# Polynomials on GpSimd in the first stage, three pairs ahead, and a reordered second stage

## The chip, the cores and the metric

The kernel runs on one core of one Trainium2 chip. The metric is the device time of one execution in microseconds (us). Five engines work beside each other and meet through semaphores: TensorE (PE, matrix products and transposes), VectorE (DVE), ScalarE (ACT), GpSimd (POOL) and SyncE (SP, which here issues nearly all DMAs).

## The reference

The input x is 128 sequences of 64 channels and 1024 times, float32. Two residual layers follow one another:

```python
# layer 0: a small network over the channels of each sequence, its first weights chosen by a session id
h   = gelu(einsum('bct,bch->bht', x * cmask, W_sess[ids]) + b_sess[ids])   # 64 -> 128
x   = x + (einsum('bht,hs->bst', h, W2) + b2) * tmask                      # 128 -> 64
# layer 1: a causal convolution over time, one kernel of 1024 taps per channel
dt, A = exp(log_dt), -exp(log_A_real) + 1j * A_imag
Ct  = C * (exp(A * dt) - 1) / A
K   = 2 * einsum('hn,hnl->hl', Ct, exp(A * dt * arange(1024))).real        # 64 modes n per channel h
x   = x + (causal_conv(x, K) + x * D) * mask
```

## The kernel before, in words

**First stage** (`stage1` on every engine, the helpers at lines 728 to 961 and 1102 to 1152). It takes 64 pairs of sequences p; the 64 channels of both sequences of a pair fill the 128 partitions. For each pair ACT scales x and rounds it to float16 (`split_hi`, L734), DVE computes the remainder in float16 (`split_lo`, L928), PE makes the hidden layer with float16 products of these halves (`hidden`, L1111 and L1113), ACT applies gelu to each of the two sequences (L748), PE makes the output layer in float32 (`output`, L1123) and DVE adds it to x (`add_mlp`, L938). SP then stores the pair to a scratch in DRAM and loads a later pair. PE's order is: hidden(p), output(p-1). The constant `AHEAD` says how many pairs ahead the split of x is made: after the gelu of pair p, ACT splits pair p+AHEAD, and DVE does the remainder of pair p+AHEAD and then the add of pair p. The split tile `xs` has `NS` = 4 slots. From pair `SHARE_PAIR` = 40 on, every second first half is made by DVE (L919) instead of ACT.

Beside this POOL makes the tables of the convolution from the parameters. It works one operation after the other (`link`: each one waits for the one before). It forms the real and imaginary exponents (`tab_re`, `tab_im`, 128x320 each), which ACT turns into an exponential and two sines after pair 7 (`TRIG_PAIR` = 8, L782 to L787; DVE makes two reciprocals there); POOL then multiplies powers into `near` and `far` tables, and combines the far tables with the coefficients into `far_u` (the semaphore `s_gmat` counts when it is there) and `far_v`. At pair `K_PAIR` = 40, behind hidden(40), PE makes the first 256 taps of each kernel from `far_u` (`kernel_products`, L1134); behind the gelu of the first sequence, ACT copies them out (L739), and PE waits for this copy before output(39). Two pairs later SP turns these taps through DRAM (`turn_kernel`), POOL adds the direct term and rounds to `k_hi`, DVE computes `k_lo` at `SPLIT_PAIR` = 46 (L911), SP stores both, and from `TOEP_PAIR` = 54 on SP loads the Toeplitz tables of channels 0 to 3 (`load_toeplitz`), one at each of four pairs.

**Second stage** (`step2` on every engine). It takes 64 channels h. A channel is 4 chunks of 256 times; each chunk has an own product (L1228, a Toeplitz product within the chunk, 6 matmuls), and what earlier chunks carry over goes through a state of 128 modes. Three states are made one after the other: `take_in` (L1205) brings a chunk into the state, and from the second on L1210 adds the turned state before. ACT and DVE take each state out of PSUM as two float16 halves (`split_state`, L807 and L989). `carried` (L1237) multiplies a state into the next chunk. Beside this PE turns the next channel (`turn`, L1167) and its table (`turn_gen`, L1187), which ACT and DVE split (`split_u`, L796 and L968; `split_in`, L802 and L976). The finished rows are scaled by ACT (`unscale`, L812), and DVE copies them into the output tile (`finish`, L999), which SP stores. POOL makes the tables of a channel two channels ahead (`make_tables`, L505 to L510). PE's order within a channel is: take_in 0, turn of the next channel's first half, own 0, take_in 1, turn_gen and the other half of the turn, own 1, take_in 2, own 2 and 3, carried 1 to 3.

Between the stages ACT issues four row copies by DMA (`copy_last_rows`, L768), `turn_first` (L1178) turns channel 0, and DVE makes the mask of the convolution (L1034).

## Time and profile before

| what | value |
|---|---|
| time, median of 3 runs | 597.56 us (597.05 to 599.54) |
| the profiled execution, its own time | 596.74 us |
| its span, from the first to the last instruction | 594.7 us |
| mean granted clock of TensorE | 0.986 |
| busy over the span: PE, DVE, ACT, POOL | 573.5, 444.9, 400.9, 434.0 us |
| first stage: first hidden product to last add | 11.5 to 237.55 us |
| second stage: from there to the end | 237.55 to 594.7 us |

Busy time of an engine is the sum of its instructions' times. A matmul's time reaches until its result is there, and the next one is issued earlier, so the distance between two starts says more than a duration. A granted clock of 1.00 is 2.4 GHz and one of 0.50 is 1.2 GHz.

### The profile page before, as it was taken

What the parts mean: (1) busy time and instruction counts of PE and PEld (TensorE: products, weight loads), DVE (VectorE), ACT (ScalarE), POOL (GpSimd) and SP (SyncE); (2) the same over time, 40 slices, a digit from 0 to 9 for tenths busy, and PEclk for the clock granted to TensorE, in tenths of its full rate; (3) what the DMA queues carried; (4) which work ended last, traced back from release to release, by engine and by line L of the source; (5) the groups of instructions that cost most, each with busy time, mean ns of one, the idle gap of its engine ahead of it and who ended that gap; (6) DMA issues with size and microseconds to landing.
All of it is one profiled execution on the core that took longest, in us unless ns stands there. A gap on an engine that the chain in (4) does not pass through costs nothing.

```text
span 594.7 us, 17024 instructions
## 1 busy us (share of the span) xinstructions
PE 573.5 (96%) x5760; PEld 404.2 (68%) x5760; DVE 444.9 (75%) x809; ACT 400.9 (67%) x703; POOL 434.0 (73%) x538
## 2 busy tenths in 40 slices
PE   6988999999998999999999999999999999999996
PEld 4222323232332232899999999999999999999995
DVE  5774888978899897567766776677667766776674
ACT  3998999999786876455665566556655665566554
POOL 3839999999968000478877887788878887887780
PEclk9997999999999999799999999999999999999998
DMA  6997999999979999857777888777877887777743
GB/s 183 347 303 246 314 317 326 311 326 324 335 222 320 309 288 318 245 157 207 234 215 222 210 230 217 220 206 234 215 218 206 235 218 212 208 234 212 225 102 143
DMA packets 63634, 145.93 MB, mean 245 GB/s; under 512 B 9435, under 2 KB 30694, under 8 KB 63590
## 3 DMA queue, kind: packets, MB, share of 16 engines
q1 hardware_dynamic: 62646, 143.69, 80.6%
q10 hardware_dynamic: 944, 1.68, 0.9%
q8 instruction: 25, 0.41, 0.3%
q14 instruction: 19, 0.16, 0.1%
HBM read 75.90 MB, written 67.27 MB: 241 GB/s over the span
## 4 chain that ended last, share of the span: by engine, by line
PE 87%; ACT 5%; DVE 3%; issue 2%; DMA 1%; ACTq 0%; DVEq 0%
PE psum L1228 21%; PE psum L1123 15%; PE psum L1111 12%; PE psum L1205 11%; PE psum L1237 10%; PE psum L1167 9%; PE psum L1210 4%; ACT hid L748 2%; PE psum L1187 2%; ACT xs L734 2%; DVE xs L928 1%; DVE xt L938 1%; DMA ws_raw<-in_L_cond_W_sess_dram 1%; PE psum L1113 1%; DVE k_lo L911 0%
## 5 line engine op out<-in xcount | busy, mean ns | idle before, releaser
L1228 PE MATMUL psum<-toep,xs 128*128 128x256 f16 (+1 forms) x1536 | 159.0, 247 | 0.0
L748 ACT ACTIVATE hid<-psum,bias_all 128x1024 f32<-128x1024 f32 x128 | 135.7, 1111 | 30.9 <-PE psum L1113 26.8
L807 ACT ACTIVATE state<-psum 128x128 f16<-128x128 f32 x192 | 53.2, 277 | 145.0 <-PE psum L1205 129.0
L1228 PEld LDWEIGHTS psum<-toep,xs 128*128 128x128 f16 x1536 | 132.0, 98 | 10.6
L1123 PE MATMUL psum<-hid,w_sb 128*64 128x512 f32 x512 | 125.3, 610 | 1.0 <-ACT k_raw L739 0.5
L968 DVE SCALAR_TENSOR_TENSOR xs<-psum,xs 128x512 f16<-128x512 f32 x128 | 88.4, 691 | 44.8 <-ACT xs L796 44.8
L928 DVE SCALAR_TENSOR_TENSOR xs<-xt,channel_scale,xs 128x1024 f16<-128x1024 f32 x64 | 89.1, 1392 | 33.9 <-ACT xs L734 33.4
L505 POOL TENSOR_TENSOR gen<-far_u,near_c 128x512 f32 (+2 forms) x66 | 69.0, 1046 | 53.9 <-issue 48.9
L1111 PE MATMUL psum<-xs,w_tab 64*128 64x512 f16 x384 | 96.3, 385 | 8.8 <-ACT hid L748 6.5
L1205 PE MATMUL psum<-xs,in_tab 128*128 128x128 f16 x1152 | 96.3, 220 | 1.3 <-DVE xs L968 1.0
L1113 PE MATMUL psum<-xs,w_second 64*128 64x512 f16 x384 | 96.3, 386 | 0.0
L938 DVE SCALAR_TENSOR_TENSOR xt<-psum,b_col,xt 128x512 f32<-128x512 f32 x128 | 90.5, 741 | 6.7 <-PE psum L1123 6.0
L999 DVE COPY_PREDICATED xt<-iota_t,psum 128x512 f32<-128x512 int32 x128 | 94.3, 737 | 0.8 <-ACT psum L812 0.8
L989 DVE SCALAR_TENSOR_TENSOR state<-psum,state 128x128 f16<-128x128 f32 x192 | 54.6, 284 | 52.8 <-ACT state L807 52.8
L1111 PEld LDWEIGHTS psum<-xs,w_tab 64*128 x384 | 31.6, 95 | 91.4 <-issue 62.3
L506 POOL TENSOR_TENSOR gen<-gen,gen_t 128x512 f32<-128x512 f32 (+1 forms) x66 | 83.1, 1261 | 5.0
L505 POOL TENSOR_TENSOR turn_tab<-turn_hl,ident 128x256 f16<-128x256 f16 x64 | 40.2, 629 | 52.5 <-PE psum L1237 52.5
L1205 PEld LDWEIGHTS psum<-xs,in_tab 128*128 128x128 f16 x1152 | 75.5, 98 | 2.9 <-issue 1.5
L1167 PE MATMUL psum<-ident,xt 128*128 128x128 f32 x504 | 76.9, 276 | 0.0
L796 ACT ACTIVATE xs<-psum 128x512 f16<-128x512 f32 x128 | 75.5, 590 | 1.6 <-PE psum L1167 1.2
L812 ACT ACTIVATE psum<-psum 128x512 f32<-128x512 f32 x128 | 75.8, 592 | 1.1 <-PE psum L1237 1.0
L1123 PEld LDWEIGHTS psum<-hid,w_sb 128*64 128x64 f32 x512 | 31.3, 137 | 65.9 <-issue 63.6
(157 smaller groups left out, 761.7 us busy)
## 6 DMA issues: line engine op xcount, KB each, us to landing
xt<-in_x_dram SPq DMA_DIRECT2D x64, 512.0 KB, 5.8
x_scratch<-xt SPq DMA_DIRECT2D x128, 256.0 KB, 4.3
out_dram<-xt SPq DMA_DIRECT2D x63, 512.0 KB, 3.0
xt<-x_scratch SPq DMA_DIRECT2D x59, 512.0 KB, 5.4
toep<-k_halves SPq DMA_DIRECT2D x64, 128.0 KB, 5.9
w_second<-w_tab SPq DMA_DIRECT2D x64, 32.0 KB, 5.0
xt<-x_scratch ACTq DMA_DIRECT2D x3, 448.0 KB, 6.4
xt<-x_scratch SPq DMA_DIRECT2D x2, 448.0 KB, 6.1
```

What stands on the lines that cost most here:

```text
L505: mul = lambda o, a, b: nc.gpsimd.tensor_tensor(o, a, b, ALU.mult)
L748: nc.scalar.activation(hid[:, p % 2, j, :], flat(hid_banks(p, j)), ACT.Gelu, bias=bias_all[:, 2 * p + j:2 * p + j + 1], scale=UNSCALE).the ...
L928: V.scalar_tensor_tensor(out=xs[:, p % NS, 1, :], in0=xt[:, p % XS, :], scalar=channel_scale[:, p:p + 1], in1=xs[:, p % NS, 0, :], op0=ALU ...
L938: V.scalar_tensor_tensor(out=xt[:, s, cols], in0=mlp_banks[:, half, :], scalar=b2_col[:, 0:1], in1=xt[:, s, cols], op0=ALU.add, op1=ALU.ad ...
L968: V.scalar_tensor_tensor(out=u_lo[:, s % 2, blocks, :].rearrange("p k b -> p (k b)"), in0=turn_bank(q), scalar=SCALE, in1=u_hi[:, s % 2, b ...
L999: V.copy_predicated(xt[:, XO + s % NX, cols], mask[:, cols].bitcast(I32), backwards).then_inc(out_ready, 1)
L1111: M(hid_banks(p, 0)[:, bank, :], w_flat[:, bass.ds(at + weight * HID, HID)], xs[0:H, p % NS, half, cols], start=n == 0, stop=n == 2)
L1113: ins = M(hid_banks(p, 1)[:, bank, :], w_second[H:P, p % NW, weight, :], xs[H:P, p % NS, half, cols], start=n == 0, stop=n == 2)
L1123: ins = M(mlp_banks[j * H:(j + 1) * H, bank, :], w2_sb[:], hid[:, p % 2, j, bank * HALF:(bank + 1) * HALF], start=True, stop=True)
L1167: ins = nc.tensor.transpose(turn_bank(q)[:, b * P:(b + 1) * P], xt[:, XO + s, k * P:(k + 1) * P], ident[:])
L1205: ins = M(state_bank(c), in_tab[:, s % 2, table, b, :], u_halves[half][:, s % 2, PER * c + b, :], start=b == 0 and n == 0, stop=c == 0 and ...
L1228: M(y[:, 0:CHUNK - b * P], u_halves[u][:, s % 2, PER * c + b, :], toep[:, s % NT, half, b * P:CHUNK], start=c % 2 == 0 and b == 0 and n == ...
```

## The change

- `AHEAD` goes from 2 to 3.
- The exponential and the two sines of the exponent tables leave ACT and are made by POOL as polynomials; ACT keeps the Tanh. POOL also makes `k_lo`, which DVE made.
- `K_PAIR`, `SPLIT_PAIR` and `TOEP_PAIR` go from 40, 46 and 54 to 48, 56 and 59; the turn of the taps through DRAM is split in two pieces of SP's program; two Toeplitz tables are loaded at pairs 59 and 60, and the other two after the channel loads 5 and 6 at the start of the second stage. ACT's first load of rows moves from pair 59 to pair 60.
- In the second stage `state` gets two buffers. PE's order becomes: take_in 0 of channel h, carried 1 to 3 of channel h-1, take_in 1, the whole turn and turn_gen of the next channel, take_in 2, all own products of h. ACT and DVE follow: both `unscale` stand ahead of `split_state(1)`, and `split_out` and one `finish` stand between `split_state(0)` and `split_state(1)`. The first channel's turn begins when the first half of the last add is there, ahead of turn_gen.

```diff
-    AHEAD = 2
+    AHEAD = 3
-        state = sb("state", [P, CHUNKS - 1, 2, B], F16)
+        state = sb("state", [P, 2, CHUNKS - 1, 2, B], F16)
-        K_PAIR = 40
-        SPLIT_PAIR = 46
-        TOEP_PAIR = 54
+        K_PAIR = 48
+        SPLIT_PAIR = 56
+        TOEP_PAIR = 59
...
# SP, stage1
                     if p == K_PAIR + 2:
-                        turn_kernel()
+                        store_turned()
+                    if p == K_PAIR + 4:
+                        load_turned()
...
-                    if p == SPLIT_PAIR:
+                    if p == SPLIT_PAIR + 1:
                         store_kernel()
-                    if TOEP_PAIR <= p < TOEP_PAIR + NT:
+                    if TOEP_PAIR <= p < TOEP_PAIR + 2:
...
# POOL
-            nc.gpsimd.tensor_scalar(tab_im[:], tab_im[:], PI_BELOW, -PI_BELOW, ALU.min, ALU.max).then_inc(s_tables, 1)
+            link(nc.gpsimd.tensor_scalar(tab_im[:], tab_im[:], PI_BELOW, -PI_BELOW, ALU.min, ALU.max))
+            def polynomial(o, a, factors):
+                link(line(o, a, factors[0], factors[1]))
+                for c in factors[2:]:
+                    link(mul(o, o, a))
+                    link(shifted(o, o, c, 1.0))
+            turns = outer[:].rearrange("p h x -> p (h x)")[:, 0:5 * H].rearrange("p (k h) -> p k h", h=H)
+            link(mul(tab_k[:], tab_im[:], tab_im[:]))
+            polynomial(tab_c[:], tab_k[:], TWICE_SIN_HALF)      # 5 factors
+            link(mul(tab_c[:], tab_c[:], tab_im[:]))
+            polynomial(turns, tab_k[:], COS_HALF)               # 6 factors
+            link(mul(tab_im[:], tab_c[:], turns))
+            link(nc.gpsimd.tensor_scalar(tab_re[:], tab_re[:], LOWEST, 0.0, ALU.max, ALU.min))
+            link(line(tab_k[:], tab_re[:], 1.0 / math.log(2.0), MAGIC))
+            link(shifted(tab_k[:], tab_k[:], -MAGIC, 1.0))
+            for part in LN2_PARTS:                              # 2 parts
+                link(scaled(turns, tab_k[:], -part))
+                link(add(tab_re[:], tab_re[:], turns))
+            polynomial(turns, tab_re[:], [1.0 / math.factorial(n) for n in range(7, -1, -1)])
+            link(shifted(tab_re[:].bitcast(I32), tab_k[:], 127.0, float(1 << 23)))
+            link(mul(tab_re[:], turns, tab_re[:]))
...
-            pool.wait_ge(s_trig, 4)
...
-            scaled(k_hi[:], k_rows[:], SCALE).then_inc(s_ksplit, 1)
+            link(scaled(k_rows[:], k_rows[:], SCALE))
+            link(scaled(k_hi[:], k_rows[:], 1.0))
+            sub(k_lo[:], k_rows[:], k_hi[:]).then_inc(s_ksplit, 1)
...
# ACT
-            act.wait_ge(s_tables, 1)
-            nc.scalar.activation(tab_re[:], tab_re[:], ACT.Exp).then_inc(s_trig, 1)
-            nc.scalar.activation(tab_c[:], tab_im[:], ACT.Sin, scale=0.5).then_inc(s_trig, 1)
-            act.wait_ge(s_trig, 3)
-            nc.scalar.activation(tab_im[:], tab_im[:], ACT.Sin).then_inc(s_trig, 1)
...
# PE, step2
                     take_in(i, s, 0)
+                    if begun:
+                        for c in range(1, CHUNKS):
+                            carried(i * NX + s - 1, s - 1, c)
+                    take_in(i, s, 1)
                     if more:
                         turn(i + over, slot, 0, False)
-                    own(i, s, 0, first)
-                    take_in(i, s, 1)
-                    if more:
                         turn_gen(i + over, slot)
                         turn(i + over, slot, 1, False)
-                    own(i, s, 1, first)
                     take_in(i, s, 2)
-                    own(i, s, 2, first)
-                    own(i, s, 3, first)
-                    for c in range(1, CHUNKS):
-                        carried(i, s, c)
+                    own(i, s, first)
```

## Rows read from the trace of the kernel before

**Rows 1.** The page: the chain that ended last, shares of the span by engine.

```profile
PE 87%; ACT 5%; DVE 3%; issue 2%; DMA 1%; ACTq 0%; DVEq 0%
```

**Rows 2.** Busy time by stretch: window, length, PE, PEld, DVE, ACT, POOL, PEclk, DMA.

```profile
300.00:400.00 100.00, 100.00 (x1242) 95.19 (x1241) 73.07 (x169) 58.86 (x149) 81.61 (x93) 1.00 0.81 219
```

**Rows 3.** Timeline of PE, first stage: start, us, line, tiles, count.

```profile
38.66 0.39 PE L1111 MATMUL psum<-xs,w_tab 64*128 64x512 f16 x1
...
49.73 3.23 PE L1123 MATMUL psum<-hid,w_sb 128*64 128x512 f32 x8
...
54.28 1.94 PE L1123 MATMUL psum<-hid,w_sb 128*64 128x512 f32 x8
...
149.96 1.94 PE L1123 MATMUL psum<-hid,w_sb 128*64 128x512 f32 x8
153.23 1.23 PE L1134 MATMUL psum<-emat,far_u 128*16 128x16 f32 x128
```

**Rows 4.** Timeline around the functions on ACT.

```profile
47.05 0.60 PE L1111 MATMUL psum<-xs,w_tab 64*128 64x512 f16 x1 [5.05 <-ACT hid L748]
```

**Rows 5.** Timeline of POOL, the exponent tables and the wait behind them.

```profile
29.00 0.46 POOL L548 TENSOR_SCALAR tab_k<-tab_k 128x320 f32<-128x320 f32 x1
29.54 0.86 POOL L506 TENSOR_TENSOR tab_im<-tab_im,tab_k 128x320 f32<-128x320 f32 x1
30.49 1.51 POOL L510 TENSOR_SCALAR tab_k<-tab_k 128x320 f32<-128x320 f32 x1
...
44.54 0.24 POOL L510 TENSOR_SCALAR small<-tab_im 128x64 f32<-128x64 f32 x1 [9.42 <-ACT tab_im L787]
```

**Rows 6.** Timeline of POOL beside DVE, late in the first stage.

```profile
164.75 0.32 POOL L510 TENSOR_SCALAR turn_c<-tab_im,is_top 128x64 f32<-128x64 f32 x1
...
164.93 1.28 DVE L928 SCALAR_TENSOR_TENSOR xs<-xt,channel_scale,xs 128x1024 f16<-128x1024 f32 x1 [0.54 <-ACT xs L734]
165.04 1.36 POOL L510 TENSOR_SCALAR turn_t<-tab_c,is_bottom 128x64 f32<-128x64 f32 x1
...
167.18 0.30 POOL L510 TENSOR_SCALAR turn_c<-turn_c 128x128 f32<-128x128 f32 x1
167.51 0.74 DVE L919 TENSOR_SCALAR xs<-xt,channel_scale 128x1024 f16<-128x1024 f32 x1
167.56 1.04 POOL L510 TENSOR_SCALAR turn_hl<-turn_c 128x128 f16<-128x128 f32 x1
```

**Rows 7.** Timeline of POOL: the last four parts of far_u.

```profile
140.01 3.78 POOL L506 TENSOR_TENSOR far_u<-far_u,outer 128x256 f32<-128x256 f32 x4
```

**Rows 8.** Timeline of PE and DVE around k_lo.

```profile
177.37 2.19 DVE L911 SCALAR_TENSOR_TENSOR k_lo<-k_rows,k_hi 64x256 f16<-64x256 f32 x1
177.94 1.94 PE L1123 MATMUL psum<-hid,w_sb 128*64 128x512 f32 x8
...
193.19 1.94 PE L1123 MATMUL psum<-hid,w_sb 128*64 128x512 f32 x8
```

**Rows 9.** Timeline of one channel of the second stage, PE's own rows and the split of a state.

```profile
400.83 0.50 PE L1205 MATMUL psum<-xs,in_tab 128*128 128x128 f16 x6
401.16 0.61 PE L1167 MATMUL psum<-ident,xt 128*128 128x128 f32 x4
...
401.67 0.29 DVE L989 SCALAR_TENSOR_TENSOR state<-psum,state 128x128 f16<-128x128 f32 x1 [0.79 <-ACT state L807]
...
405.25 1.15 PE L1237 MATMUL psum<-out_tab,state 128*128 128x256 f16 x9
406.24 0.28 PE L1205 MATMUL psum<-xs,in_tab 128*128 128x128 f16 x2
```

**Rows 10.** Timeline of the first and of the last channel.

```profile
241.79 1.64 DVE L1034 TENSOR_SCALAR iota_t<-iota_t,len_f 128x1024 f32<-128x1024 f32 x1
...
243.47 0.29 DVE L989 SCALAR_TENSOR_TENSOR state<-psum,state 128x128 f16<-128x128 f32 x1
...
586.98 0.49 PE L1205 MATMUL psum<-xs,in_tab 128*128 128x128 f16 x6 [0.29 <-DVE state L989]
```

More of the change, by code:

```diff
@@ L474, in _ @@
                 load_channel(h, h)
+                if h - PARTED < NT - 2:
+                    load_toeplitz(h - PARTED + 2, h - PARTED + 2)
             stage2_step(0, True, False)
@@ L803, in split_in, with split_state @@
                                      scale=SCALE).then_inc(in_hi_done, 1)
-            def split_state(h, c):
+            def split_state(h, s, c):
                 act.wait_ge(state_made, 3 * h + c + 1)
-                nc.scalar.activation(state[:, c, 0, :], state_bank(c), ACT.Copy,
+                nc.scalar.activation(state[:, s % 2, c, 0, :], state_bank(c), ACT.Copy,
                                      scale=S_SCALE * UNSCALE).then_inc(state_hi_done, 1)
@@ L1006, in step2 @@
                     begun = not (first and s == 0)
-                    split_state(h, 0)
-                    if more:
-                        split_u(i + over, slot, 0)
-                    split_state(h, 1)
-                    if more:
-                        split_in(i + over, slot)
+                    split_state(h, s, 0)
+                    split_out(i, s)
                     if first and s == 1:
@@ L1016, in step2 @@
                         finish(h - 1, s - 1, 1)
-                    if more:
-                        split_u(i + over, slot, 1)
-                    split_state(h, 2)
+                    split_state(h, s, 1)
                     if begun:
@@ L1022, in step2 @@
                     if more:
-                        split_out(i + over, slot)
+                        split_u(i + over, slot, 0)
+                        split_in(i + over, slot)
+                        split_u(i + over, slot, 1)
+                    split_state(h, s, 2)
             def stage2():
@@ L1209, in take_in @@
                     for n, (table, half) in enumerate(TERMS):
-                        ins = M(state_bank(c), turn_tab[:, s % 2, table, :], state[:, c - 1, half, :],
+                        ins = M(state_bank(c), turn_tab[:, s % 2, table, :], state[:, s % 2, c - 1, half, :],
                                 start=False, stop=n == 2)
@@ L1217, in chunk_of_y, with own, carried @@
                 return y_bank(s, 1 - c // 2)[:, at:at + CHUNK]
-            def own(i, s, c, first):
+            def own(i, s, first):
                 h = i * NX + s
-                if c == 0:
-                    pe.wait_ge(t_loaded[s % NT], 16 * (i * (NX // NT) + s // NT + 1))
-                    if not (first and s < 2):
-                        pe.wait_ge(out_ready, 2 * h - 2)
-                y = chunk_of_y(s, c)
-                for b in range(PER):
-                    for n, (half, u) in enumerate(TERMS):
-                        M(y[:, 0:CHUNK - b * P], u_halves[u][:, s % 2, PER * c + b, :], toep[:, s % NT, half, b * P:CHUNK],
-                          start=c % 2 == 0 and b == 0 and n == 0, stop=False)
-            def carried(i, s, c):
-                h = i * NX + s
+                pe.wait_ge(t_loaded[s % NT], 16 * (i * (NX // NT) + s // NT + 1))
+                if not (first and s < 2):
+                    pe.wait_ge(out_ready, 2 * h - 2)
+                for c in range(CHUNKS):
+                    y = chunk_of_y(s, c)
+                    for b in range(PER):
+                        for n, (half, u) in enumerate(TERMS):
+                            M(y[:, 0:CHUNK - b * P], u_halves[u][:, s % 2, PER * c + b, :], toep[:, s % NT, half, b * P:CHUNK],
+                              start=c % 2 == 0 and b == 0 and n == 0, stop=False)
+            def carried(h, s, c):
                 if c == 1:
@@ L1236, in carried @@
                 for n, (half, u) in enumerate(TERMS):
-                    ins = M(chunk_of_y(s, c), state[:, c - 1, u, :], out_tab[:, s % 2, half, :],
+                    ins = M(chunk_of_y(s, c), state[:, s % 2, c - 1, u, :], out_tab[:, s % 2, half, :],
                             start=False, stop=c % 2 == 1 and n == 2)
@@ L1245, in step2 @@
                     more = not (last and over)
+                    begun = not (first and s == 0)
                     take_in(i, s, 0)
+                    if begun:
+                        for c in range(1, CHUNKS):
+                            carried(i * NX + s - 1, s - 1, c)
+                    take_in(i, s, 1)
                     if more:
                         turn(i + over, slot, 0, False)
[L1249 to L1251 removed]
                         turn_gen(i + over, slot)
                         turn(i + over, slot, 1, False)
[L1254 removed]
                     take_in(i, s, 2)
[L1256 to L1259 removed]
+                    own(i, s, first)
+            pe.wait_ge(x1_ready, 2 * PAIRS - 1)
+            turn_first(0)
+            turn_gen(0, 0)
             pe.wait_ge(x1_ready, 2 * PAIRS)
[L1262 to L1263 removed]
             turn_first(1)
@@ L1268, in _ @@
             step2(CSTEPS - 1, False, True)
+            for c in range(1, CHUNKS):
+                carried(H - 1, NX - 1, c)
 _INS = ['x', 'itok_B_0_7', 'itok_B_2182_4065', 'itok_B_78_3631', '_lenS', 'L0_cond_W_sess', 'L0_cond_b_sess',
```

51 lines of the change are left out of this document (22 added, 29 removed).

## The prediction

> **What bounds the kernel now.** I read the chain that ended last first: 87% of it is PE [rows 1]. Then the busy times by stretch: in the middle of the second stage PE is busy for all of 100 us at full clock [rows 2], and one channel, from one first product to the next, lasts 406.24 - 400.83 = 5.41 us [rows 9]. Every matmul there starts as soon as the one before lets it: the six products of 400.83 take 0.33 us, 0.055 each, and the nine carried ones from 405.25 to 406.24 0.11 each [rows 9]. That is the number of columns at 2.4 GHz, so an order of PE's work can't make a channel shorter unless it takes a wait away, and there is none. The first stage I read by the distance between the starts of the output products. From 54.28 to 149.96 there are 29 pairs, 3.30 us each [rows 3]; the undisturbed pairs among them are 3.27. What is more than 3.27 a pair is what the change can win in the first stage: (a) after pair 8 PE stands for 5.05 us, for ACT's functions [rows 4]; (b) small delays; (c) a disturbance around `k_lo` [rows 8]. The timeline of POOL is read last, as POOL gets the work.
>
> **The change part by part.** All of it against the profiled execution's 596.74 us; its median is 597.56, 0.82 more, which is added at the end.
>
> *Functions off ACT.* hidden(8) starts at 38.66 and output(9) at 54.28 [rows 3]. Undisturbed, output(9) would start two pairs and 1.40 us (hidden's own time) behind hidden(8): 38.66 + 2 x 3.27 + 1.40 = 46.60. The difference, 54.28 - 46.60 = 7.7 us, goes. It holds the 5.05 us of standing and the matmuls at half clock behind it, which show as 3.23 us for eight output products where 1.94 is usual [rows 3]. The Tanh stays, a small operation with no table load ahead of it; PE has about 0.5 us of room there. Term: -7.7, bounds -5.05 and -7.7.
>
> *Three pairs ahead.* Of 29 pairs at 3.30 where 3.27 is possible, 29 x 0.03 = 0.9 us are delays by a late remainder of DVE; with a whole pair more of room these go. Term: -0.9, bounds 0 and -0.9. The first pairs are no later: the third split falls into time in which ACT waits for the first hidden products. What stands behind the longer queue of DVE is the add, which must be done before the next output product.
>
> *k_lo moved to POOL.* DVE spends 2.19 us on it [rows 8]. From 177.94 to 193.19 there are four pairs, 15.25 us where 4 x 3.27 = 13.08 are possible: 2.2 us lost. Not all goes, because POOL now works longer beside DVE, which also has half of the first halves by then. I take -1.5, bounds 0 and -2.2. POOL's three operations instead of one cost about 1 us, beside PE.
>
> *The polynomials, and when `far_u` is there.* Counting from the diff, POOL gets 19 operations on two tensors and 22 on one, of 128x320. Start to start these are 30.49 - 29.54 = 0.95 and 29.54 - 29.00 = 0.54 [rows 5]: 18.1 + 11.9 = 30 us. Against this the wait of 9.4 for ACT goes [rows 5]. But POOL does not run freely: each remainder of DVE (L928, one a pair) stops it. An operation of 0.32 us takes 1.36 where DVE's starts at 164.93 [rows 6], and the one of 30.49 takes 1.51 where 0.46 is usual [rows 5]: 1.0 us lost a pair, of 3.27. DVE's own first halves (L919) stop it too: 1.04 for 0.30 at 167.56 [rows 6]; I take 0.5 each. `far_u` is there at 140.01 + 3.78 = 143.8 now [rows 7]. After the change, some 14 more pairs pass beside a working POOL, and 5 of DVE's first halves: 143.8 - 9.4 + 30 + 14 x 1.0 + 5 x 0.5 = 180.9 us. Bounds: 174 (two-tensor operations at 0.85, 0.8 lost a pair, nothing for first halves) and 183 (0.74 for each first half, 1.1 a pair).
>
> By the Trainium skill, "SBUF — State Buffer", section "Who interferes with whom", a DVE instruction with two SBUF inputs and a GpSimd instruction share a port pair that one of them holds for the whole instruction. By that the loss would be DVE's 1.28 us a pair and 0.74 a first half: 14 x 0.28 + 5 x 0.24, another 5 us later. The trace has the stop, at 1.0 us instead of 1.28.
>
> *The wait at K_PAIR = 48.* hidden(48) starts 40 pairs after hidden(8): 38.66 + 40 x 3.27 = 169.5, and ends at 170.9. Then `kernel_products` waits for `far_u`, and output(47), the add of pair 47 and the copy to DRAM are queued behind it; ACT waits in the copy of the taps, ahead of its second gelu. So PE stands from 170.9 to 180.9: +10.0, bounds +3 and +12. Before, the same wait had 9 us of room (143.8 against 153.2 [rows 3, 7]). After so long a stand the clock is at half, as after the 5.05 us. The products of the taps, 1.23 us [rows 3], would take 1.2 more, and the eight output products behind them 3.23 instead of 1.94, 1.3 more: +2.5, bounds 0 and +4. What follows is not late: the taps are turned about pair 52, `k_lo` is ready around 208, SP stores it at pair 57, and the tables of channels 0 and 1 are ready some 15 us before the second stage.
>
> *The second stage.* The same matmuls, so 5.41 us a channel stay. One change from float16 to float32 products less in each channel is worth some 0.006 us, -0.4 in all, bounds 0 and -0.4. The cover of the states gets thinner: a state is split 0.8 us after its last product (401.16 to 401.96 [rows 9]). take_in 2 needs the second state; between them stand ten transposes, 1.1 us, where `own(1)` and transposes stood, 1.2. But ACT does two `unscale` first, and the second can begin only 0.2 us behind the last carried product; it leaves ACT free just as the state is ready. Room: 0.15 to 0.3 us. I take no wait, bound +0.3 us x 62 = +19.
>
> *The seam and the end.* At the first channel there is no carried product to cover the first state, and DVE's mask (1.64 us) stands ahead of its split, which comes at 243.47 [rows 10]. PE would stand about 0.6 us; the earlier turn gives 0.2 back, since ACT's row copies hold it anyway: +0.4, bounds -0.5 and +2. At the last channel there are no transposes: take_in 2 follows take_in 1 at once and stands 0.9 us where it stood 0.29 [rows 10]: +0.6.
>
> Sum: -7.7 - 0.9 - 1.5 + 10.0 + 2.5 - 0.4 + 0.4 + 0.6 = +3.0, 599.8 in the profiled execution; with 0.82 it is 600.6 us. The likeliest case stands at the edge of what can be told from no change (0.5%, 3.0 us).
>
> **The rivals.** *POOL is in time* (not slower). If the loss beside DVE is smaller in chains of small operations, or the polynomials overlap more, `far_u` comes by 171 and the wait has no price: 600.6 - 12.5 = 588.1. It decides from 10 us less of POOL's work, and of 37 us added that is more than a quarter. For it: the same gate had 9 us of room. Against it: the loss of 1 us shows at every pair in the rows. *The state hand-over becomes a wait* in every channel of the second stage: 0.2 us over its room gives 62 x 0.2 = +12, 613. Against it: ACT's and DVE's durations, 0.28 each, leave room. *A shorter wait than I take*, 4 to 6 us with less at half clock: 593 to 596. This lies between.
>
> **How the numbers follow.** The long wait at pair 48 has 0.65, half of it over +3 and half within; POOL in time or nearly so 0.25; the hand-over 0.06; the rest 0.04. That gives slower 0.40, same 0.32, faster 0.28. The range reaches from POOL in time to the upper bound of the wait: 588 to 604.5; the likeliest case alone is 597 to 604.5.
>
> **What would show it.** Right: no standing after pair 8; one standing of PE behind hidden(48), released by POOL's `far_u`, with half clock behind it; channels of 5.41 us; 0.9 us at the last take_in 2. Wrong: `far_u` before 171, or a PE in the second stage that waits for `state` in each channel.

## The result, and the profile after

The changed kernel takes 601.42 us (median of 20 runs, 598.74 to 603.39) against 598.44 us of the kernel before in 20 runs beside it: ratio 1.0051, 95% interval 1.0038 to 1.0064, so 0.5% slower. The profiled execution has 599.66 us against 596.74 and a span of 597.6 us against 594.7, that is +2.9 us; its mean granted clock is 0.983. The breakdown below is of this one execution of each kernel.

The chain that ended last, page of the changed kernel, shares by engine:

```profile
PE 64%; POOL 27%; DVE 4%; issue 2%; DMA 1%; SPq 1%; ACT 1%; ACTq 0%; DVEq 0%; POOLq 0%
```

Before it was PE 87% and POOL in none of the shares [rows 1]. Now the chain runs through POOL's table operations until `far_u`, which is 27% of the span, and only from there along PE. The sum of PE's work has not changed (572.9 us busy against 573.5).

Timeline of the changed kernel, around pair 48 (start, us, engine, line, operation, count, the idle time before it and its releaser):

```profile
170.32 0.39 PE L1129 MATMUL psum<-xs,w_tab 64*128 64x512 f16 x1
...
177.19 2.78 POOL L518 TENSOR_TENSOR far_u<-far_u,outer 128x256 f32<-128x256 f32 x4
180.02 1.41 PE L1152 MATMUL psum<-emat,far_u 128*16 128x16 f32 x128 [8.23 <-POOL far_u L518]
181.92 3.32 PE L1141 MATMUL psum<-hid,w_sb 128*64 128x512 f32 x8 [0.49 <-ACT k_raw L777]
```

hidden(48) starts at 170.32. `far_u` is there at 179.97, and PE has stood 8.2 us by then. The eight output products behind it take 3.32 us where 1.94 is usual. This is the picture of [rows 3, 4] again, 130 us later: the stand after pair 8 is gone, and there is one at pair 48, where PE has to wait for `far_u`. This wait is called the gate below.

The waits of PE from 224 to 262 us, changed kernel (engine, line, releaser: us in total, times, longest):

```profile
PE psum L1196 <- DMA xt<-x_scratch: 2.1, 1, 2.1
PE psum L1228 <- DVE state L1010: 1.2, 1, 1.2
PE psum L1141 <- ACT hid L786: 0.5, 1, 0.5
```

The same of the kernel before:

```profile
PE psum L1205 <- DVE xs L968: 1.0, 1, 1.0
PE psum L1187 <- DVE xt L938: 0.9, 1, 0.9
```

Busy time by stretch, changed kernel (window, length, PE, PEld, DVE, ACT, POOL, PEclk, DMA share, GB/s):

```profile
170.00:190.00 20.00, 11.28 (x184) 4.21 (x184) 7.77 (x10) 7.49 (x8) 19.51 (x32) 0.74 0.70 226
...
240.00:250.00 10.00, 8.80 (x60) 8.31 (x60) 5.20 (x11) 3.73 (x9) 3.37 (x3) 0.52 0.95 239
```

The same window 240 to 250 of the kernel before:

```profile
240.00:250.00 10.00, 9.03 (x79) 8.28 (x79) 6.45 (x12) 3.25 (x9) 3.91 (x4) 0.66 0.96 276
```

PE is busy for 11.28 of the 20 us around the stand, at a mean clock of 0.74. The rest of the loss is at the seam, the stretch from the last add of the first stage to take_in 0 of the third channel. The clock is at half (1.2 GHz) from 239.4 to 249.6 us, 10.2 us long, against 240.1 to 246.9, 6.8 us, before.

The +2.9 us, by points that both traces have:

| stretch | before | after | difference |
|---|---|---|---|
| start to the end of the last add | 237.55 | 237.47 | -0.08 |
| last add to take_in 0 of the third channel | 17.30 | 19.21 | +1.91 |
| 61 channels from there | 5.4066 each | 5.4000 each | -0.40 |
| last take_in 0 to the end of the span | 10.05 | 11.48 | +1.43 |

Of the last line 0.98 us are the carried products of channel 62, which the new order puts behind this point; they are missing in the second line for the same reason. So the seam costs 1.91 + 0.98 = 2.9 us, the end 1.43 - 0.98 = 0.5, and the first stage as a whole nothing.

Within the first stage I count, at each hidden product, by how much it starts later than 3.27 us after the one before. Pairs 9 and 10: 5.12 and 2.57 before, 0.22 and 0 after, -7.5 in all. Pairs 15 to 47: 0.9 before, 0.7 after, -0.2. The pair behind the tap products: 1.75 before, 11.58 after, +9.8. Pairs 48 to 51, around `k_lo`: 2.2 before, nothing after. Sum -0.1.

### The profile page after: what moved, and what is told of

It is laid out like the page before. It is cut to its first block, busy times and chain, and to the rows that moved or that the text cites. A ratio compares the mean times of both kernels' runs of the same rounds, so it can differ in the third digit from the quotient of the medians.

```text
span 597.6 us, 17071 instructions
## 1 busy us (share of the span) xinstructions
PE 572.9 (96%) x5760; PEld 405.6 (68%) x5760; DVE 453.9 (76%) x808; ACT 396.2 (66%) x697; POOL 475.2 (80%) x581
## 4 chain that ended last, share of the span: by engine, by line
PE 64%; POOL 27%; DVE 4%; issue 2%; DMA 1%; SPq 1%; ACT 1%; ACTq 0%; DVEq 0%; POOLq 0%
PE psum L1247 21%; PE psum L1223 11%; PE psum L1255 10%; PE psum L1185 9%; POOL outer L517 5%; PE psum L1228 4%; PE psum L1141 3%; PE psum L1205 2%; PE psum L1129 2%; POOL small L517 2%; POOL outer L521 1%; DVE xs L951 1%; POOL tab_c L517 1%; POOL near_s L517 1%; POOL near_c L517 1%
## 5 line engine op out<-in xcount | busy, mean ns | idle before, releaser
L1247 PE MATMUL psum<-toep,xs 128*128 128x256 f16 (+1 forms) x1536 | 137.5, 246 | 0.0
L839 ACT ACTIVATE state<-psum 128x128 f16<-128x128 f32 x192 | 54.5, 284 | 120.3 <-PE psum L1223 116.8
L1247 PEld LDWEIGHTS psum<-toep,xs 128*128 128x128 f16 x1536 | 120.8, 98 | 8.9
L951 DVE SCALAR_TENSOR_TENSOR xs<-xt,channel_scale,xs 128x1024 f16<-128x1024 f32 x64 | 93.6, 1462 | 23.4 <-ACT xs L772 22.9
L1129 PE MATMUL psum<-xs,w_tab 64*128 64x512 f16 x384 | 95.0, 382 | 2.0 <-ACT hid L786 1.5
L1131 PE MATMUL psum<-xs,w_second 64*128 64x512 f16 x384 | 95.1, 382 | 0.0
L828 ACT ACTIVATE xs<-psum 128x512 f16<-128x512 f32 x128 | 76.9, 601 | 24.8 <-PE psum L1185 17.0
L517 POOL TENSOR_TENSOR gen<-far_u,near_c 128x512 f32 (+2 forms) x66 | 70.3, 1065 | 24.3 <-issue 19.3
L844 ACT ACTIVATE psum<-psum 128x512 f32<-128x512 f32 x128 | 74.5, 582 | 9.9 <-PE psum L1255 2.0
L1223 PEld LDWEIGHTS psum<-xs,in_tab 128*128 128x128 f16 x1152 | 78.6, 99 | 3.2 <-issue 0.9
```

Of the source, the lines that this page charges most:

```text
L517: mul = lambda o, a, b: nc.gpsimd.tensor_tensor(o, a, b, ALU.mult)
L951: V.scalar_tensor_tensor(out=xs[:, p % NS, 1, :], in0=xt[:, p % XS, :], scalar=channel_scale[:, p:p + 1], in1=xs[:, p % NS, 0, :], op0=ALU ...
L1129: M(hid_banks(p, 0)[:, bank, :], w_flat[:, bass.ds(at + weight * HID, HID)], xs[0:H, p % NS, half, cols], start=n == 0, stop=n == 2)
L1131: ins = M(hid_banks(p, 1)[:, bank, :], w_second[H:P, p % NW, weight, :], xs[H:P, p % NS, half, cols], start=n == 0, stop=n == 2)
L1223: ins = M(state_bank(c), in_tab[:, s % 2, table, b, :], u_halves[half][:, s % 2, PER * c + b, :], start=b == 0 and n == 0, stop=c == 0 and ...
L1247: M(y[:, 0:CHUNK - b * P], u_halves[u][:, s % 2, PER * c + b, :], toep[:, s % NT, half, b * P:CHUNK], start=c % 2 == 0 and b == 0 and n == ...
```

## The experiments

**The theory after the result.** PE stands at pair 48 because 37 us more of POOL's work end after hidden(48); the seam costs more because a DMA of SP is late. The rivals are these: the cost at pair 48 is a matter of the clock and goes with any stand however short; the seam's cost is the new order of the second stage or the mask on DVE; and what is won in the first stage is given back at the seam. All spans and points below come from the profiled executions. The start of hidden(3) lies between 22.2 and 24.6 us in the traces, whatever the kernel, so the first stage is read as the time from hidden(3) to hidden(63): 208.70 before, 208.65 after.

**1. The gate four pairs later.**

```diff
-        K_PAIR = 48
+        K_PAIR = 52
```

> The changed kernel with K_PAIR = 52 instead of 48, nothing else. In the changed kernel far_u was there at 180.0 us while PE had finished hidden(48) at 171.7 and stood for 8.2 us. Theory (the wait for far_u is a plain cost on PE): hidden(52) would end at 170.3 + 4 x 3.27 + 1.4 = 184.8 us, far_u comes by 182.5 at the latest, so PE does not stand, pair 49 loses its 9.8 us, and the time falls by 9 to 10 us, to about 591.5 us. Rival (the later tables now hold up the start of the second stage, or DVE, shared with POOL, becomes the bound in pairs 52 to 60): the last add of the first stage falls by less than 5 us from 237.5.

Measured: 593.58 us (6 runs) against 599.26, ratio 0.9906 (0.987 to 0.9943). hidden(3) to hidden(63) is 198.70 us, 9.95 less than with 48. At the gate PE waits 0.5 us for DVE's add and 0.5 in ACT's copy, and never for POOL: `far_u` is there at 183.64, 1.1 us later than I allowed for, and the tap products start at 186.19. The clock is full until 230.5. The span, 591.9, is only 5.6 shorter than the changed kernel's 597.6: hidden(3) starts 1.5 us later in this execution, and the seam takes 3.1 back. Timeline of this kernel at the seam, SP's queue and PE:

```profile
227.67 1.61 SPq L327 DMA_DIRECT2D xt<-x_scratch  x2
```

```profile
233.11 0.44 PE L1196 MATMUL psum<-ident,xt 126*128 126x126 f32 x1 [4.90 <-DMA xt<-x_scratch]
```

and its window behind it:

```profile
230.00:240.00 10.00, 6.12 (x38) 5.89 (x38) 2.33 (x4) 1.72 (x4) 0.00 (x0) 0.52 0.96 266
```

PE stands 4.90 us there, and the half clock lasts 13.7 us instead of 10.2. The third channel starts 22.34 us after the last add, 3.1 later than in the changed kernel. So the gate's stand is POOL's, and of the 10 us that a gate in time is worth, a third is given back at the seam in this execution, where the DMA engines are 0.96 busy.

The gate at 52 is not in time in every execution. In the traces of runs 7 and 11, which have the same gate, `far_u` is there only at 186.95 and 186.56, and PE stands 2.46 and 2.36 us for it (line below, run 7); in runs 3, 8, 10 and 12 it does not stand for POOL. POOL's chain falls 3 us behind run 1's over the stage in these two, and why is open.

```profile
187.00 1.23 PE L1152 MATMUL psum<-emat,far_u 128*16 128x16 f32 x128 [2.46 <-POOL far_u L518]
```

**2. Two pairs later only.** `K_PAIR = 50`.

> The changed kernel with K_PAIR = 50. hidden(50) would end at 178.3 us and far_u come at 181, so PE stands some 2.7 us. Theory A (a short stand costs only its length, the clock stays at full): the pair behind it loses 2.7 us over the 1.75 of the tap products, and the granted clock shows no half there. Theory B (any stand brings the half clock): about 2.7 + 1.5 to 2.5 us.

Measured: 595.98 us in one run, span 593.9. Timeline of this kernel:

```profile
182.85 1.23 PE L1152 MATMUL psum<-emat,far_u 128*16 128x16 f32 x128 [3.14 <-POOL far_u L518]
```

PE stands 3.14 us for `far_u`, and the pair starts 4.65 us over the normal 1.75 of a gate. The clock drops to half for 3.4 us, from 184.1, behind the tap products. A short stand can thus have a price of clock too, here 1.5 us of the 4.65. It doesn't always: behind the stands of 2.46 and 2.36 us in runs 7 and 11 the clock stays at 1.00.

**3. Only two pairs ahead.** As 1, with the old `AHEAD`.

```diff
-    AHEAD = 3
+    AHEAD = 2
-            split_lo(2)
```

> The changed kernel with K_PAIR = 52 and AHEAD = 2 instead of 3 (the third split ahead of the loop goes too). Theory (the third pair is what removes the small delays by a late remainder of DVE): the starts of the hidden products show delays of 0.1 us in the pairs 15 to 40 again, together about 1 us, and more between 40 and 60 where DVE makes half of the first halves beside a working POOL, 2 to 4 us. Rival (it is worth nothing now): hidden(63) starts within 0.5 us of its place in the run with three pairs and K_PAIR = 52, apart from the first two pairs.

Measured: 592.88 us in one run. hidden(3) to hidden(63) is 201.70 us against 198.70, so three pairs ahead are worth 3.0 us with POOL busy for 180 us, in a dozen small delays between pairs 10 and 49. With the gate at 52 but a stand for POOL (runs 7 and 11) the same stretch is 200.5 and 200.4 us, so two executions of one kernel can differ by over half of that. The seam took 2.7 of it back: its third channel starts 19.65 us after the last add instead of 22.34. The kernel ends no later than kernel 1.

**4. The new first stage with the old second stage.** PE, ACT and DVE have `step2` and `turn_first` as before; SP, POOL and the first stage are the changed kernel's.

> The kernel before with the first stage of the changed one (AHEAD 3, polynomials, K_PAIR 48, the later Toeplitz loads) and the second stage and its start in the order of before. Theory (the first stage ends no earlier or later, 237.5 us against 237.55, and what the change lost lies in the start of the second stage): last add at 237.5, first take_in at 241.4 to 242, time within 1 us of before. Rival (SP's later loads cause the late start whatever the order): first take_in at 242.5 to 243, time 1 to 2 us over before.

Measured: 599.97 us in one run, span 597.9. Waits of PE at the seam, this kernel:

```profile
PE psum L1203 <- DMA xt<-x_scratch: 2.8, 1, 2.8
PE psum L1212 <- DVE xt L964: 0.9, 1, 0.9
```

Half clock is from 239.2 for 10.2 us, as in the changed kernel, and the third channel is reached 20.47 us after the last add. The late seam is there without the new order of the second stage: 3.2 us more than before. The first take_in comes at 245.1 us, where I had expected 241.4 to 242 and the rival, SP's later loads, 242.5 to 243. So the rival came out, and by more than it said; the time of one run, 599.97 against 599.26 of before, can't decide it. What this kernel and the changed one have in common is SP's queue. SP issues in order, and the Toeplitz loads of channels 0 and 1 stand at pairs 59 and 60, ahead of the small loads of the last rows. SP of the kernel before, of the changed kernel, and of this one:

```profile
234.39 1.49 SPq L322 DMA_DIRECT2D xt<-x_scratch  x2
```

```profile
235.32 1.50 SPq L327 DMA_DIRECT2D xt<-x_scratch  x2
```

```profile
235.93 1.42 SPq L327 DMA_DIRECT2D xt<-x_scratch  x2
```

**5. The old first stage with the new second stage.** SP and POOL are as before too.

> The kernel before, with only the second stage and its start in the changed order (state in two buffers, carried products a channel later, turn_first ahead of turn_gen); the first stage is that of before. Theory (the order of the second stage is nearly free: each channel 5.400 instead of 5.407 us, 0.4 us less in all, 0.5 us more at the last channel, and less than 1 us at the start): time within 1 us of before, first take_in at 241.0 to 241.9. Rival (the new order of the start costs the 1.6 us by which the first take_in of the changed kernel was later): first take_in at 242.5 to 243.5 and about 2.5 us over before.

Measured: 599.38 us (10 runs) against 599.07, ratio 1.0012 (0.9984 to 1.0039): no difference. Channels are 5.400 us. Take_in 0 of the third channel is 18.59 us after the last add; with 0.98 us of carried work less before it, this is 2.3 us worse than before. PE stands 1.48 for a small copy and 1.20 at the first state, and the half clock lasts 10.2 us. I had expected less than 1 us there. In this trace the new order thus has a share in the loss at the seam; the medians put the whole kernel at +0.7 us, with an interval from -1.0 to +2.3. The shares don't add up: by the traces the queue alone costs 3.2 us (run 4), the order alone 2.3, and both together 2.9. Each alone lengthens the half clock from 6.8 to 10.2 us, and both together don't lengthen it again.

**6. Half of DVE's remainder left out.** From pair 4 on, `split_lo` makes 512 of the 1024 columns; the other half of the tile keeps old values, so part of the precision is left out.

```diff
+                n = T if p < NS else HALF
-                V.scalar_tensor_tensor(out=xs[:, p % NS, 1, :], ...
+                V.scalar_tensor_tensor(out=xs[:, p % NS, 1, 0:n], ...
```

> The changed kernel, but from pair 4 on DVE makes the remainder of x for only the first 512 of 1024 columns (the other half keeps old values, so that part of the precision is left out). DVE's operation is then about half as long. Theory (POOL loses about 1.0 us at each of these operations, because both use the same way to memory): it loses about 0.5 instead, in 43 pairs some 20 us less, and far_u is there at 158 to 162 us instead of 180.0; PE does not stand behind hidden(48), and the first stage ends some 9.8 us earlier. Rival (POOL's slowness has another cause, its own or DMA's): far_u stays at 178 to 180.

Measured: 593.35 us in one run. `far_u` is made 29 us earlier than in the changed kernel, more than I expected. Timeline of POOL and PE, this kernel:

```profile
146.96 3.77 POOL L518 TENSOR_TENSOR far_u<-far_u,outer 128x256 f32<-128x256 f32 x4
...
173.24 1.08 PE L1142 MATMUL psum<-hid,w_sb 128*64 128x512 f32 x4 [0.55 <-ACT k_raw L777]
177.50 1.08 PE L1142 MATMUL psum<-hid,w_sb 128*64 128x512 f32 x4 [3.18 <-issue]
```

I had forgotten that a POOL which ends earlier meets fewer remainders. About 51 of them pass before 179.97 (three ahead of pair 48) and some 45 before 150.73; at 1.0 us each whole and 0.5 each half, an estimate, that is 51 - 22.5 = 28.5 us, and 29.2 were measured. So the loss goes with the length of DVE's operation, at about 1.0 us for the whole one, and no stand for `far_u` is left. But the first stage gains 5 us and not the 9.8 I expected: hidden(3) to hidden(63) is 203.49 us, 4.8 more than in kernel 1. Between the two halves of output(47) PE issues nothing for 3.18 us, with no releaser that the trace shows, and the clock is at half for 3.4 us behind it, from 178.6. What PE waited for there I can't tell.

**7. SP's queue in another order.** `K_PAIR = 52`; the small loads of the last rows ahead of the stores of pair 61, the two Toeplitz loads behind them.

```diff
+                    if p == PAIRS - 3:
+                        for n in range(PAIRS - NX, PAIRS - 4):
+                            sp.wait_ge(*stored(n))
+                        for h in range(EARLY):
+                            load_rows(sp, h, 2 * (PAIRS - NX), 2 * (PAIRS - 4))
...
-                    if TOEP_PAIR <= p < TOEP_PAIR + 2:
-                        if p == TOEP_PAIR:
-                            sp.wait_ge(s_kstored, 64)
-                        load_toeplitz(p - TOEP_PAIR, p - TOEP_PAIR)
...
+                        sp.wait_ge(s_kstored, 64)
+                        for n in range(2):
+                            load_toeplitz(n, n)
```

> The changed kernel with K_PAIR = 52, and in SP's program at pair 61 the two small row loads of channels 0 and 1 stand ahead of the stores of pair 61; the two Toeplitz tables that were loaded at pairs 59 and 60 are loaded behind those stores. With K_PAIR = 52 alone PE stood 4.9 us at the start of the second stage for this row load, issued at 227.7 and landed at 233.1 us, 4.1 us after the last add. Theory (SP's order makes the load late): it is issued 1.2 to 2 us earlier and PE stands 2 to 3.5 us; 1.5 to 3 us are won. Rival (the DMA engines are full there, 0.98 of their time, so the load lands no earlier however early it is issued): PE still stands 4.4 us or more.

Measured: 590.36 us in one run, span 588.3. Timeline of SP and waits of PE at the seam, this kernel:

```profile
226.07 0.64 SPq L327 DMA_DIRECT2D xt<-x_scratch  x2
```

```profile
PE psum L1196 <- DMA xt<-xt: 1.4, 1, 1.4
```

The row load is issued 1.60 us earlier than in kernel 1. PE no longer stands for it; 1.4 us for a copy within SBUF are left of 4.9. The half clock lasts 6.8 us instead of 13.7, and the third channel is reached 17.47 us after the last add instead of 22.34. So the seam is 4.9 us shorter with the queue's new order. That is the difference of two traces. Run 10, with the same queue, has its third channel at 19.32, 3.0 less than kernel 1, and its first take_in is 1.8 us later than this one's, ahead of anything that the edit of run 10 touches; so a seam read from one trace is uncertain by some 2 us. The span is 3.7 shorter than kernel 1's, because the pair behind the gate is late by 4.27 us in this execution, where it was 2.28: this is the stand of 2.46 us for `far_u` that is shown in run 1.

**8. As 7, the table's turn first and the mask late.**

```diff
+            turn_gen(0, 0)     # ahead of turn_first(0)
             turn_first(0)
...
-                V.tensor_scalar(mask, iota_t[:], len_f[:, 0:1], None, ALU.is_lt)...
+                # the same, behind split_state(1) of channel 0
```

> As the run before, and at the start of the second stage turn_gen stands ahead of turn_first again, and DVE makes the mask behind the split of the second state of channel 0 instead of ahead of the split of the first. Theory (the mask held the first state and PE by 0.6 to 1 us, and turn_gen fills part of the wait for the rows): 1 to 1.5 us less between the last add and the second channel's first take_in than with SP's order alone, and a time of 587 to 591 us, 1.4 to 1.8% faster than before. Rival (the wait for the rows hides both): nothing more than SP's order gives.

Measured: 588.16 us (5 runs) against 599.07, ratio 0.9829 (0.9803 to 0.9855). Take_in 0 of channel 0 comes 3.63 us after the last add (3.86 in kernel 7), the third channel's 18.15 (17.47). The stand at the first state is 0.36 (0.45 in kernel 7), but PE then waits 1.23 for a copy of channel 1. The second channel's first take_in comes 12.75 us after the last add, where kernel 7 has 12.07; I had expected 1 to 1.5 us less. So by the traces these two edits win nothing at the seam.

**9. The changed kernel with SP's new order.** As 7, but `K_PAIR = 48`.

> The changed kernel as it is, K_PAIR = 48, with only SP's order changed: the small row loads of channels 0 and 1 ahead of the stores of pair 61, the first two Toeplitz loads behind those stores. In the changed kernel PE stood 2.1 us for this row load, the first take_in came 5.5 us after the last add (3.8 before), and the clock was at half for 10.2 us instead of 6.8. Theory (the late row load is what lengthens the seam, through its wait and through the longer half clock): first take_in 3.8 to 4.5 us after the last add, half clock for 6.8 us, 1.5 to 3 us less, a time within 1 us of the kernel before; the stand behind hidden(48) stays. Rival (the new order of turn_first, turn_gen and the mask is the cause): the seam keeps 5 us or more and the gain is under 1 us.

Measured: 599.63 us (10 runs) against 599.79, ratio 0.9986 (0.9958 to 1.0014). This is 0.65% below the changed kernel's ratio, some 3.9 us, and with the intervals of both some 2 to 6. The medians of runs 1 and 10 say the same of this order with the gate at 52, where run 10 makes the mask late as well: 0.63% less. Waits of PE at the seam, this kernel:

```profile
PE psum L1196 <- DMA xt<-xt: 1.4, 1, 1.4
PE psum L1228 <- DVE state L1010: 1.2, 1, 1.2
```

The stand for the row load is gone, and take_in 0 of channel 0 comes 4.19 us after the last add instead of 5.52. But the half clock still lasts 10.2 us, where I expected 6.8, the first state still costs 1.2, and the third channel comes after 18.57 us instead of 19.21, only 0.6 less. The gate's pair still costs 11.85. The span of the profiled execution, 598.2, is 0.6 over the changed kernel's, also because hidden(3) starts 1.5 us later. So the trace doesn't show the gain of the medians. One thing on record bears on it: the ten executions have mean granted clocks from 0.978 to 0.994, while all twenty of the changed kernel lie between 0.978 and 0.984, and the profiled one has 0.981. The faster executions of this kernel had a higher clock than the one in the trace; where in them it was higher isn't recorded.

**10. As 7, with only the mask late.**

> K_PAIR = 52, SP's order as in the run before, and the mask made behind the split of channel 0's second state; turn_first stays ahead of turn_gen. Theory (DVE's mask delays the first state and PE behind it): the second part of take_in 1 follows the first six products with under 0.5 us of standing instead of about 1.2, and the third channel starts 0.5 to 1 us earlier after the last add than the 17.5 us of the run without it. Rival (the clock or the small copies to channel 1 decide): 17.0 to 18.2 us, no difference that can be told.

Measured: 590.8 us (4 runs), ratio 0.9843 (0.9798 to 0.9888). The third channel comes 19.32 us after the last add, where I expected 0.5 to 1 less than 17.47. The first 1.8 of this are there at take_in 0 of channel 0, in a wait of 1.96 us for the row load. From there to the third channel it is 13.66 us against 13.61 in kernel 7, and the first state costs 0.40 against 0.45. So the mask is not what holds the seam; in the changed kernel it takes 0.74 us, not the 1.64 of [rows 10].

**11. As 10, with matmuls of zeros in PE's gaps.** 20, 16 and 12 products of 128 columns, into a bank of PSUM that nothing reads, behind the last output, behind the wait for the last add, and behind `turn_first`.

```diff
+            def fill(n):
+                for _ in range(n):
+                    M(psum[:, 4, 0:P], zeros16[:], zeros16[:], start=True, stop=True)
```

> As the run before, with 48 small matmuls of zeros on PE around the start of the second stage (20 behind the last output product, 16 behind the wait for the last add, 12 behind turn_first), into a bank that nothing uses then. Theory (what PE loses there is mostly the half clock after its waits): the half clock does not appear or is shorter than 6.8 us, and the third channel starts 14 to 15.5 us after the last add; time 585.5 to 587.5 us. Rival (the clock still falls): as the run before, or up to 1 us later for the added matmuls.

Measured: 591.78 us (6 runs), ratio 0.9853 (0.982 to 0.9887). Now the seam itself runs at full clock, and the second channel is reached 9.59 us after the last add. Then, timeline of this kernel:

```profile
243.28 0.73 PE L1186 MATMUL psum<-ident,xt 128*128 128x128 f32 x4 [2.26 <-DMA xt<-x_scratch]
```

PE stands 2.26 us for rows of channel 2, the clock falls to half for 3.4 us behind it, and the third channel is reached after 19.11 us, as without the zeros, and the time is no better than run 10's. The 14 to 15.5 us that I expected did not come: the gain of a full clock ended at the next DMA.

**12. As 11, with the rows of channel 2 first.** SP loads the last piece of channel 2's rows ahead of the large pieces of channels 3 and 4, which leave pair 63 and are issued behind it.

```diff
-                    if p == PAIRS - 1:
-                        for h in range(EARLY + 1, PARTED):
-                            load_rows(sp, h, 0, 2 * (PAIRS - NX))
-            for h in range(EARLY, PARTED):
+            load_rows(sp, EARLY, 2 * (PAIRS - NX), 2 * PAIRS)
+            for h in range(EARLY + 1, PARTED):
+                load_rows(sp, h, 0, 2 * (PAIRS - NX))
```

> As the run with the zero matmuls, but SP issues the small last piece of channel 2 ahead of the large pieces of channels 3 and 4 instead of behind them. In the run with the zero matmuls the clock stayed up, the second channel started 9.6 us after the last add, and then PE stood 2.3 us for the rows of channel 2 and the clock fell. Theory (that piece is late because it is queued behind two loads of 448 KB): PE does not stand for channel 2 or under 0.7 us, the third channel starts 15 to 16.5 us after the last add instead of 19.1, and the time is 2 to 3 us less than that run's, 588 to 589.5 us. Rival (the DMA engines are full, so another channel's rows come late in its place, or the stores of the last pairs hold this piece): the third channel 18 us or more after the last add, or a new stand at channel 3 or 4; no gain.

Measured: 587.81 us (5 runs, 586.27 to 588.43) against 598.04, ratio 0.9828 (0.9803 to 0.9852), span 585.7. Windows of this kernel, and its waits of PE from 224 to 262:

```profile
230.00:240.00 10.00, 9.64 (x120) 9.01 (x118) 5.82 (x13) 4.13 (x11) 3.82 (x3) 1.00 0.54 148
240.00:250.00 10.00, 9.64 (x119) 9.05 (x118) 7.75 (x17) 5.76 (x15) 8.25 (x10) 1.00 0.81 264
```

```profile
PE psum L1141 <- ACT hid L785: 0.5, 1, 0.5
PE psum L1252 <- DMA toep<-k_halves: 0.4, 1, 0.4
PE psum L1233 <- DVE state L1009: 0.4, 1, 0.4
```

No half clock is left before 585.5 us, and no wait in this stretch is over 0.5 us. The third channel comes 14.99 us after the last add, 4.2 less than in the changed kernel. It is faster than both kernels, by 1.7% than the one before. Against kernel 8 its trace is 3.2 us ahead at the third channel, but the medians (587.81 and 588.16, each beside its own runs of the kernel before) don't tell the two apart.

The runs side by side (us; "3rd" is take_in 0 of the third channel after the last add):

| kernel | hidden(3) to (63) | last add | 3rd | half clock at the seam | ratio |
|---|---|---|---|---|---|
| before | 208.70 | 237.55 | 17.30 | 6.8 | 1 |
| changed | 208.65 | 237.47 | 19.21 | 10.2 | 1.0051 |
| 1: gate at 52 | 198.70 | 229.01 | 22.34 | 13.7 | 0.9906 |
| 2: gate at 50 | 202.60 | 233.67 | 19.63 | 10.2 | one run |
| 3: 52, two ahead | 201.70 | 230.43 | 19.65 | 10.2 | one run |
| 4: new first stage only | 208.77 | 237.51 | 20.47 | 10.2 | one run |
| 5: new second stage only | 209.41 | 240.59 | 18.59 | 10.2 | 1.0012 |
| 6: half the remainder | 203.49 | 232.45 | 17.83 | 6.8 | one run |
| 7: 52, SP's order | 200.52 | 229.84 | 17.47 | 6.8 | one run |
| 8: 7, turn_gen first, mask late | 198.97 | 229.87 | 18.15 | 6.8 | 0.9829 |
| 9: 48, SP's order | 208.48 | 238.82 | 18.57 | 10.2 | 0.9986 |
| 10: 7, mask late | 198.91 | 229.29 | 19.32 | 10.2 | 0.9843 |
| 11: 10, zeros | 200.36 | 229.45 | 19.11 | none, later 3.4 | 0.9853 |
| 12: 11, rows first | 198.90 | 229.24 | 14.99 | none | 0.9828 |

## Why the prediction came out, and where its steps missed

The time was 601.4 where 600.6 was predicted, +2.9 us in the profiled execution where +3.0 was. The 0.8 between the two times is mostly that the kernel before has a median of 598.44 in twenty runs, where 597.56 in three was the base. That the sum is so near is luck in part: the terms of the first stage make +2.4 and measured -0.1, and the seam was put at +0.4 and measured +2.9. Two misses of 2.5 us cancel.

- *Functions off ACT*, -7.7: measured -7.5. The stand and its half clock are gone [rows 3, 4].
- *Three pairs ahead*, -0.9: measured -0.2. Delays of 0.7 us are left. Run 3 shows why the term is no measure of the edit: with POOL's longer chain, two pairs ahead would have cost 3.0 us more. The delays of before were read as the whole price, and those that the change itself would bring without the edit were left out.
- *k_lo to POOL*, -1.5: measured -2.2, the upper bound. All of the disturbance of [rows 8] was `k_lo`'s: it is gone in run 3 too, but for 0.3 us, though that kernel is only two pairs ahead. What POOL does in its place delays no pair.
- *When `far_u` is there*, 180.9: measured 179.97. The sum from [rows 5, 6] held within 1 us, bounds 174 and 183. DVE's interference, 1.0 us a remainder, is borne out by run 6. By the Trainium skill, "SBUF — State Buffer", section "Who interferes with whom", the pair of ports that DVE and GpSimd share is an exclusive lock. An estimate in which POOL loses the whole length of DVE's instruction each time puts `far_u` 5 us later, at 186. The trace agrees that DVE's instruction stops POOL, at about 1.0 us of 1.28 and not at its whole length.
- *The stand at pair 48*, 10.0 and 2.5 for the clock: measured 9.8 for both, the term that was mis-sized. The stand was 8.2, because hidden(48) starts 0.8 later than I counted (small delays before it were set to nothing) and `far_u` is 0.9 earlier. The clock cost 1.6: the output products as expected (3.32 for 1.94), the tap products hardly at all (1.41 for 1.23), where I had doubled them. Other traces have 1.27 and 1.43 for them at half clock (runs 4 and 9) and 1.22 to 1.62 at full, so no price of the half clock can be told from their length.
- *The second stage*, 5.41 a channel and -0.4: measured 5.400 and -0.4. The hand-over of the state did not become a wait. Timeline of one channel of the changed kernel:

```profile
403.80 0.50 PE L1223 MATMUL psum<-xs,in_tab 128*128 128x128 f16 x6
404.13 0.33 PE L1228 MATMUL psum<-state,turn_tab 128*128 128x128 f16 x3
...
404.50 0.28 ACT L839 ACTIVATE state<-psum 128x128 f16<-128x128 f32 x1
404.81 0.29 DVE L1010 SCALAR_TENSOR_TENSOR state<-psum,state 128x128 f16<-128x128 f32 x1
...
405.40 0.50 PE L1223 MATMUL psum<-xs,in_tab 128*128 128x128 f16 x6
405.74 0.33 PE L1228 MATMUL psum<-state,turn_tab 128*128 128x128 f16 x3
```

  The state is split at 405.10, and the product that reads it starts at 405.74. The room is 0.6 us, not 0.15 to 0.3: I had counted it to take_in's first product, which doesn't read the state, instead of to L1228.
- *The seam*, +0.4 with a bound of +2: measured 2.9, the step that failed. I priced PE's order and DVE's mask there, and gave no price to the half clock and to SP, though the change moves four loads in SP's queue. The row load is issued 0.93 us later (235.32 for 234.39), PE stands 2.1 us for it, the first state costs 1.2 where I had 0.6, and the half clock lasts 3.4 us longer. Runs 4, 7 and 9 show that the queue costs something, run 5 that the new order does in its trace, and runs 10 and 8 that the mask is not it. How the 2.9 divides stays open: mending the queue alone takes off 0.6 us at the third channel in the trace of run 9 and 3.9 by its median, and the order alone costs 2.3 in the trace of run 5 and 0.7 by its median.
- *The last channel*, +0.6: measured +0.5, 0.78 us of standing where 0.29 was [rows 10].

Of the rivals, POOL in time was put at 12.5 us less. Run 1 makes it true: it gives 10.0 us in the first stage, and by the ratios (1.0051 to 0.9906) 8.7 in the kernel. In its trace 3.1 us went into the seam, which no rival had, and `far_u` came no earlier; the gate came later. The hand-over of the state is refuted by the channel above, and the shorter wait is what run 2 made.

## What to carry to other kernels

A gate that is moved with the work behind it has to be sized by the slowed engine: POOL's operations counted with what DVE takes from them came within 1 us of the truth, and four pairs more of room turned a loss of 0.5% into a gain of 0.9%. It needs room on top: with four pairs more PE still stood for POOL in two of seven traces. What is won ahead of a stretch that waits for DMAs can be given back there, here 3.1 of 10 us, so count every DMA that is moved and ask which small load stands behind it. Where several traces of one stretch differ by 2 us, an edit worth less is judged by medians and not by a trace. Of a term that looks like noise in the old trace, ask what it would be in the new one.

## What the runs showed of the hardware

- The clock went to half for 3.4 us behind a stand of PE of 3.14 us at the gate (run 2) and behind one of 2.26 us at the seam (run 11). It stayed at full behind stands of 2.46 and 2.36 us at the gate (runs 7 and 11). So the length of the stand alone doesn't say which comes.
- Eight matmuls of 512 columns (float32) take 1.94 us at full clock and 3.32 at half. 128 matmuls of 16 columns take 1.27 to 1.43 us at half (changed kernel, runs 4 and 9) and 1.22 to 1.62 at full (the kernel before and the other runs), with no price that can be told.
- POOL loses about 1.0 us beside each DVE remainder of 128x1024 and, by the estimate in run 6, about half of that beside one of 128x512; halving it brought `far_u` 29 us earlier. DVE's remainder (128x1024) takes 1.46 us in the mean in the changed kernel against 1.39 before, where POOL has less work in the first stage.
- One gap of 3.18 us in PE, between two output products and with no releaser (run 6), stays unexplained.
